# Loads of seven stages moved into the normalisation that runs before each of them

**Profiler page.** The page is one execution under the profiler, slowest core; times in us unless marked ns, Lnnn a source line. Parts: engine busy times, 40 slices in busy tenths (PEclk is TensorE's granted clock), DMA queues, the critical chain, the costliest instruction groups (busy, mean ns, idle before and its releaser), DMA issues. The chain is left out here.

```text
span 4336.6 us, 74135 instructions
## 1 busy us (share of the span) xinstructions
PE 3814.3 (88%) x30090; PEld 1341.2 (31%) x30090; DVE 3390.8 (78%) x3555; ACT 2661.3 (61%) x4847; POOL 404.8 (9%) x315
## 2 busy tenths in 40 slices
PE   5888888688888877799999999999889788888889
PEld 2222223222222232233333333333244322222243
DVE  6999993599999537698888889898411399999455
ACT  2999996269999822245445444544433279999734
POOL 1000000100000015000000000000012200000036
PEclk6999998779999988899999999999989789999989
DMA  2000000110000011000000000000021100000021
GB/s 66 2 5 5 2 5 10 56 19 5 2 5 5 4 37 26 1 6 6 11 6 6 6 11 6 6 11 6 11 83 34 47 7 5 2 5 5 4 76 42
DMA packets 54766, 71.25 MB, mean 16 GB/s; under 512 B 20608, under 2 KB 32529, under 8 KB 53777
## 3 DMA queue, kind: packets, MB, share of 16 engines
q1 hardware_dynamic: 53856, 65.40, 5.6%
q10 hardware_dynamic: 576, 1.18, 0.1%
HBM read 55.41 MB, written 8.00 MB: 15 GB/s over the span
## 5 line engine op out<-in xcount | busy, mean ns | idle before, releaser
L777 DVE TENSOR_REDUCE att_tile_max<-psum 128x2 f32<-128x1024 f32 x1536 | 1745.7, 1211 | 40.6 <-PE psum L625 40.3
L761 ACT ACTIVATE att_probs<-psum 128x512 f32<-128x512 f32 x3072 | 1630.5, 597 | 113.5 <-PE psum L637 77.4
L656 PE MATMUL psum<-att_probs,v_ext 128*32 128x256 f32 x12288 | 984.8, 393 | 29.2 <-ACT att_o_sb L746 29.2
L1268 ACT ACTIVATE att_probs<-psum,exp_scale 128x512 f32<-128x512 f32 x1024 | 619.6, 688 | 574.6 <-PE psum L1165 574.6
L625 PE MATMUL psum<-k_all,q_all 24*128 24x512 f16 x3072 | 627.8, 405 | 248.6 <-DVE att_tile_max L777 186.3
L1287 DVE TENSOR_REDUCE att_tile_max<-psum 128x2 f32<-128x1024 f32 x512 | 626.9, 1224 | 188.0 <-PE psum L1146 179.1
L637 PE MATMUL psum<-q_all,k_all 26*128 26x512 f16 x3072 | 676.3, 388 | 3.7
L1316 DVE TENSOR_TENSOR att_sums<-att_sums,att_probs 128x1024 f32<-128x1024 f32 x448 | 558.7, 1250 | 22.1 <-ACT att_probs L1268 22.1
L1182 PE MATMUL psum<-att_probs,att_v_all 128*64 128x512 f32 x2048 | 495.5, 605 | 0.0
L625 PEld LDWEIGHTS psum<-k_all,q_all 24*128 24x128 f16 x3072 | 145.7, 91 | 931.8 <-DVE att_tile_max L777 841.5
L656 PEld LDWEIGHTS psum<-att_probs,v_ext 128*32 128x32 f32 x12288 | 244.8, 108 | 381.4 <-issue 314.5
(11 more groups left out here) (319 smaller groups left out, 2868.7 us busy)
## 6 DMA issues: line engine op xcount, KB each, us to landing
moe_gate<-gates_dram SPq DMA_DIRECT2D x64, 256.0 KB, 3.3
att_inverse_all<-inv SPq DMA_DIRECT2D x64, 128.0 KB, 2.9
moe_w<-in_l_w SPq DMA_DIRECT2D x24, 256.0 KB, 5.7
k_all<-k SPq DMA_DIRECT2D x36, 96.0 KB
q_all<-q SPq DMA_DIRECT2D x36, 96.0 KB
k<-proj_parts SPq DMA_DIRECT2D x12, 256.0 KB, 2.1
q<-proj_parts SPq DMA_DIRECT2D x12, 256.0 KB, 2.5
att_inverse_all<-inv SPq DMA_DIRECT2D x36, 64.0 KB
```

What stands on the lines that cost most here:

```text
L656: mm = nc.tensor.matmul(psum[32 * j:32 * j + 32, O_BANK, at], v_ext[:, kt, 4 * g + j, :], probs[:, 4 * (s % SLOTS) + j, at], start=kt == 0 ...
L761: nc.scalar.activation(probs[:, 4 * (s % SLOTS) + j, :], psum[:, bank(("score", s, j)), :], ACT.Exp, scale=float(8 ** -0.5) / HALF_SCALE * ...
L777: nc.vector.tensor_reduce(tile_max[:, (p // TT) % 2, j0:j0 + 2, i // CH, i % CH], psum[:, 2 * (n % 2):2 * (n % 2) + 2, :], AX.X, ALU.max). ...
L1268: nc.scalar.activation(probs[:, 4 * (s % SLOTS) + j, :], psum[:, bank(("score", s, j)), :], ACT.Exp, scale=exp_scale).then_inc(ring_taken, 1)
```

**Old kernel.**

- median of 3 runs: 4338.98 us (4338.15 to 4343.28)
- profiled execution: 4338.36 us, its span 4336.6 us
- TensorE matmul busy: 3814.3 us, 88%
- VectorE busy: 3390.8 us, 78%
- ScalarE busy: 2661.3 us, 61%
- GpSimd busy: 404.8 us, 9%
- mean granted TensorE clock: 0.941
- moved by DMA: 71.25 MB, mean 16 GB/s

**Reference program.**

```python
x = x + attn0(layernorm(x)); x = x + ffn0(layernorm(x))   # 16 heads of 8; router + latent + dense 128-512-128
x = x + attn1(layernorm(x)); x = x + ffn1(layernorm(x))   # 16 heads of 8 with rotary tables; dense 128-512-128
x = x + attn2(layernorm(x)); x = x + ffn2(layernorm(x))   # 16 q, 4 kv heads of 64, rotary; 8 experts, gelu, top 2
x = x + attn3(layernorm(x)); x = x + ffn3(layernorm(x))   # 16 heads of 8; 8 experts, swiglu, top 2
```

**Patch.** Four small classes own the weight buffers and their load semaphores: narrow projection (layers 0, 1, 3), wide projection (layer 2), dense layer (layer 1) and experts (layers 2, 3). The object is made before the normalisation, whose SyncE program issues all the loads; the stage that reads the weights takes buffers and semaphores from it. Between normalisation and experts lies the routing stage, whose own loads stay where they were. Each object sits in a context of its own, with one more semaphore clearing and barrier at its end. The feed-forward part of layer 0 and the attention stages keep their loads.

```diff
+class NarrowWeights:
+    def __init__(self, nc, ctx, name, wq, wk, bq, bk, turned, rope):
+        sem = stage_semaphores(nc, ctx, name)
...
+    def load(self, sp):
+        for dst, src in self.loads:
+            sp.dma_start(dst, src).then_inc(self.w_in, 16)
+        for i, src in enumerate(self.biases):
+            sp.dma_start(self.b_row[:, i, :], src.rearrange("p o -> (o p)").partition_broadcast(P)
+                         ).then_inc(self.rows_in, 16)
+        if self.rope is not None:
+            sp.dma_start(self.cos[:, :], self.rope[0]).then_inc(self.tables_in, 16)
+            sp.dma_start(self.sin[:, :], self.rope[1]).then_inc(self.tables_in, 16)
...
+class ExpertWeights:
+    def load(self, sp):
+        w1, b1, w2, b2 = self.arrays
+        sp.dma_start(self.b1[:, :], b1).then_inc(self.b_in, 16)
+        sp.dma_start(self.b2[:, :], b2).then_inc(self.b_in, 16)
+        for e in range(8):
+            sp.dma_start(self.w1[:, e, :], w1[:, e, :]).then_inc(self.w_in[e], 16)
+            sp.dma_start(self.w2[:, e, :, :], w2[:, e, :, :]).then_inc(self.w_in[e], 16)
...
 def normalise(..., next_weights=None):
+        @block.sync
+        def _(sp):
+            if next_weights is not None:
+                next_weights.load(sp)
...
 def normalise_twice(..., next_weights=None):
             sp.dma_start(affine[:, 0:1], gain).then_inc(affine_in, 16)
             if shift is not None:
                 sp.dma_start(affine[:, 1:2], shift).then_inc(affine_in, 16)
+            if next_weights is not None:
+                next_weights.load(sp)
...
 def experts(...):
             sp.dma_start(gates_dram[:, :], gates_t[0:E, :]).then_inc(gates_out, 16)
-            sp.dma_start(b1[:, :], b1_dram).then_inc(b_in, 16)
-            sp.dma_start(b2[:, :], b2_dram).then_inc(b_in, 16)
-            for e in range(E):
-                sp.dma_start(w1[:, e, :], w1_dram[:, e, :]).then_inc(w_in[e], 16)
-                sp.dma_start(w2[:, e, :, :], w2_dram[:, e, :, :]).then_inc(w_in[e], 16)
             sp.wait_ge(gates_out, 16)
...
-            normalise(nc, psum, "norm1f", x, xn, mean_w, pick, 1e-5)
-            mlp(nc, psum, "mlp1", xn, a["l1_w1"], a["l1_b1"], a["l1_w2"], a["l1_b2"], x)
+            with ExitStack() as held:
+                weights = DenseWeights(nc, held, "dense1", a["l1_w1"], a["l1_b1"], a["l1_w2"], a["l1_b2"])
+                normalise(nc, psum, "norm1f", x, xn, mean_w, pick, 1e-5, weights)
+                mlp(nc, psum, "mlp1", xn, weights, x)
...
+            weights = ExpertWeights(nc, held, "experts2", a["l2_w1"], a["l2_b1"], a["l2_w2"], a["l2_b2"], 4)
+            normalise_twice(nc, psum, "norm2f", x, xn, t, mean_w, pick, 1e-5, a["l2_gamma"], a["l2_beta"], weights)
             route(nc, psum, "route2", t, a["l2_gate"], None, 8, gates_t, ident, "probs")
```

More of the change, by code:

```diff
@@ L49, in after, with sb @@
         eng.wait_ge(sem, value)
-def normalise(nc, psum, name, src, dst, mean_w, pick, eps):
+class NarrowWeights:
+    def __init__(self, nc, ctx, name, wq, wk, bq, bk, turned, rope):
+        def sb(n, shape):
+            return ctx.enter_context(nc.sbuf_tensor(f"{name}_{n}", shape, F32))
+        sem = stage_semaphores(nc, ctx, name)
+        self.w = sb("w", [P, 2, P])
+        self.b = sb("b", [P, 2])
+        self.b_row = sb("b_row", [P, 2, P])
+        self.w_in = sem("w_in")
+        self.rows_in = sem("rows_in")
+        self.biases = (bq, bk)
+        self.loads = [(self.w[:, 0, :], wq), (self.w[:, 1, :], wk), (self.b[:, 0:1], bq), (self.b[:, 1:2], bk)]
+        self.rope = rope
+        if rope is not None:
+            self.w_turned = sb("w_turned", [P, 2, P])
+            self.b_turned = sb("b_turned", [P, 2])
+            self.cos = sb("cos", [P, S])
+            self.sin = sb("sin", [P, S])
+            self.tables_in = sem("tables_in")
+            self.loads += [(self.w_turned[:, 0, :], turned[0]), (self.w_turned[:, 1, :], turned[1]),
+                           (self.b_turned[:, 0:1], turned[2]), (self.b_turned[:, 1:2], turned[3])]
+    def load(self, sp):
[7 more added lines that the diff above has]
+            sp.dma_start(self.sin[:, :], self.rope[1]).then_inc(self.tables_in, 16)
@@ new lines, with __init__, sb @@
+class WideWeights:
+    def __init__(self, nc, ctx, name, wq, wk, rope):
+        def sb(n, shape):
+            return ctx.enter_context(nc.sbuf_tensor(f"{name}_{n}", shape, F32))
+        sem = stage_semaphores(nc, ctx, name)
+        self.w = sb("w", [P, 10, P])
+        self.w_turned = sb("w_turned", [P, 10, P])
+        self.cos = sb("cos", [P, S])
+        self.sin = sb("sin", [P, S])
+        self.w_in = sem("w_in")
+        self.tables_in = sem("tables_in")
+        self.wq, self.wk, self.rope = wq, wk, rope
+    def load(self, sp):
+        for dst, src in ((self.w[:, 0:8, :], self.wq[0]), (self.w[:, 8:10, :], self.wk[0]),
+                         (self.w_turned[:, 0:8, :], self.wq[1]), (self.w_turned[:, 8:10, :], self.wk[1])):
+            sp.dma_start(dst, src).then_inc(self.w_in, 16)
+        sp.dma_start(self.cos[:, :], self.rope[0]).then_inc(self.tables_in, 16)
+        sp.dma_start(self.sin[:, :], self.rope[1]).then_inc(self.tables_in, 16)
@@ new lines, with __init__, sb, load @@
+class DenseWeights:
+    def __init__(self, nc, ctx, name, w1, b1, w2, b2):
+        def sb(n, shape):
+            return ctx.enter_context(nc.sbuf_tensor(f"{name}_{n}", shape, F32))
+        sem = stage_semaphores(nc, ctx, name)
+        self.w1 = sb("w1", [P, 4 * P])
+        self.w2 = sb("w2", [P, 4, P])
+        self.b1 = sb("b1", [P, 4])
+        self.b2 = sb("b2", [P, 1])
+        self.w_in = sem("w_in")
+        self.loads = [(self.w1[:, :], w1), (self.w2[:, :, :], w2), (self.b1[:, :], b1), (self.b2[:, :], b2)]
+    def load(self, sp):
+        for dst, src in self.loads:
+            sp.dma_start(dst, src).then_inc(self.w_in, 16)
@@ new lines, with __init__, sb, load @@
+class ExpertWeights:
+    def __init__(self, nc, ctx, name, w1, b1, w2, b2, out_blocks):
+        def sb(n, shape):
+            return ctx.enter_context(nc.sbuf_tensor(f"{name}_{n}", shape, F32))
+        sem = stage_semaphores(nc, ctx, name)
+        self.w1 = sb("w1", [P, 8, 4 * P])
+        self.w2 = sb("w2", [P, 8, out_blocks, P])
+        self.b1 = sb("b1", [P, 32])
+        self.b2 = sb("b2", [8, P])
+        self.b_in = sem("b_in")
+        self.w_in = [sem(f"w_in{e}") for e in range(8)]
+        self.arrays = (w1, b1, w2, b2)
+    def load(self, sp):
+        w1, b1, w2, b2 = self.arrays
[4 more added lines that the diff above has]
+            sp.dma_start(self.w2[:, e, :, :], w2[:, e, :, :]).then_inc(self.w_in[e], 16)
@@ L60, in normalise @@
+def normalise(nc, psum, name, src, dst, mean_w, pick, eps, next_weights=None):
     with ExitStack() as ctx:
@@ L132, in _, with normalise_twice @@
                                             ALU.mult).then_inc(unit_ready, 1)
-def normalise_twice(nc, psum, name, src, first, second, mean_w, pick, eps, gain, shift):
+def normalise_twice(nc, psum, name, src, first, second, mean_w, pick, eps, gain, shift, next_weights=None):
     H = CW // 2
@@ L253, in _, with project_narrow @@
                 multiply(n)
-def project_narrow(nc, psum, name, xn, mean_w, wq, wk, bq, bk, turned, rope, q_dram, k_dram, heads, fresh,
+def project_narrow(nc, psum, name, xn, mean_w, weights, q_dram, k_dram, heads, fresh,
                    k_first_in, q_first_in):
@@ L263, in project_narrow @@
         sem = stage_semaphores(nc, ctx, name)
-        w = sb("w", [P, 2, P])
-        b = sb("b", [P, 2])
-        b_row = sb("b_row", [P, 2, P])
+        w, b, b_row, rope = weights.w, weights.b, weights.b_row, weights.rope
         squares = sb("squares", [P, 2, P])
@@ L277, in project_narrow @@
         parts = sb("parts", [P, 2 * CH, 2, CW], F16)
-        w_in = sem("w_in")
-        rows_in = sem("rows_in")
+        w_in, rows_in = weights.w_in, weights.rows_in
         squares_ready = sem("squares_ready")
@@ L295, in project_narrow @@
         q_all, k_all, v_ext = heads
-        loads = [(w[:, 0, :], wq), (w[:, 1, :], wk), (b[:, 0:1], bq), (b[:, 1:2], bk)]
+        loads = weights.loads
         if rope is not None:
[L298 to L301, removed]
+            w_turned, b_turned, cos, sin = weights.w_turned, weights.b_turned, weights.cos, weights.sin
+            tables_in = weights.tables_in
             by_cos = sb("by_cos", [P, 4, CW])
             by_sin = sb("by_sin", [P, 4, CW])
-            tables_in = sem("tables_in")
-            loads += [(w_turned[:, 0, :], turned[0]), (w_turned[:, 1, :], turned[1]),
-                      (b_turned[:, 0:1], turned[2]), (b_turned[:, 1:2], turned[3])]
         NORM_BANK = 4
@@ L312, in _ @@
         def _(sp):
[L313 to L319, removed]
             def store(n, stored):
@@ L839, in _, with project_wide @@
                                         ALU.mult).then_inc(last_scaled, 1)
```

(75 more changed lines are left out.)

**Estimate beforehand.** Waits for a stage's own loads at barrier-fenced starts were taken as wholly on the path. Removing 36 us and adding 3 us for barriers gave 33 us less: 4306 us, range 4294 to 4322 us.

**Effect.** Run time went down by 0.71%.

The changed kernel takes 4309.55 us (median; 4304.46 to 4310.6) against 4338.56 us for the kernel before on the same chip: a ratio of 0.9929, 95% interval 0.9913 to 0.9945, 29 us or 0.7% less. Its profiled span is 4307.3 us against 4336.6 us.

The account below looks back on a forecast made before the run.

Parts of the forecast that it names:

- The main cause: At seven stage starts: the landing time of each stage's own loads goes, 36 us before 3 us of added barriers.
- The step that failed: Narrow projections of layers 0 and 3: VectorE's waits for the bias rows fall to 2.8 us each, 8.3 us for both.
- The wide projection: Layer 2's projection: TensorE's 9.4 us wait for the squares of the weights keeps about 2.1 us, so 7.3 us go.
- The narrow projection of layer 1: Normalisation and projection of layer 1: a gain of 9.3 us from earlier loads.
- The added barriers: One more semaphore clearing and barrier in each of seven groups: 0.4 us each, 3 us added in all.
- The dense layer and the experts: Layer 1's dense wait of 5.2 us falls by 4.3 us; the expert stages of layers 2 and 3 lose about 6.8 us.
- The rival: Attention stages: a granted clock lower by 1% adds 38 us of TensorE work, about 4350 us; chance of slower 0.02.

**Why the prediction came out where it did.**

**The main cause held.** The gain is the landing time of the loads at seven stage starts. Before, TensorE or VectorE stood at each start for 5 to 10 us until loads issued there had landed; after, no such wait is in the trace. With the loads put back into their stages and all else left as changed, the kernel took 4343.79 us against 4342.0 us for the kernel before on the same chip, so nothing else in the change gives any of the 29 us, to within 4 us. 4306 us were forecast and 4309.55 us measured, within the range of 4294 to 4322 us. That the total came so near is in part luck: 5.2 us too little in two narrow projections and 2.8 us too little in the wide one stand against 2.1 us too much in the third narrow one, and the 3 us that the forecast took off for barriers are already in these measured gains.

**The step that failed: the two narrow projections that preset buffers (layers 0 and 3).** The forecast took the waits for the bias rows, 6.0 and 7.9 us, left 2.8 us of each for the work ahead of the norm, and assumed that all behind it would only move forward, a gain of 8.3 us. It was 3.1 us. GpSimd starts two memsets with the stage, 3.51 and 6.95 us long. Moved forward, VectorE's chain of tiny instructions ran into both: a tensor_scalar of 128x2 took 0.93 us, to the end of the first memset, and the factor of 128x2 took 5.52 and 5.53 us, to the end of the second. In layer 1, which has no memset, each took 0.17 us. The kernel before paid only the tail of the second (2.79 us and 1.88 us on the first of these instructions), because it reached the place later. With the second memset held back until the factors were there the changed kernel took 4300.4 us, and the kernel before, with the same hold, 4336.83 us (4342.0 us without it, on the same chip): 36.4 us apart, and 8.3 us apart in the two stages, where 8.3 us were forecast before the barriers. So the loads were priced about rightly, and what was missed is that the earlier start was partly given back to a collision.

The Trainium skill bears on this. Its page "SBUF — State Buffer", section "Who interferes with whom", says that VectorE and GpSimd share one pair of ports as an exclusive lock, that tensor_scalar is among the instructions that can use it, and that who comes first keeps it for the whole instruction. The trace agrees: 5.52 us, ending within 0.02 us of the memset. The Trainium skill's page "VectorE: DVE Perf Modes", section "Mode 2×_2P — use both read ports for one tensor", asks for an outermost non-unit dimension that is even, or odd and equal in source and destination. The factor of 128x2, with two elements in each partition, meets that and waited. A 128x1 instruction has a single element in each partition and so no such dimension, and it did not wait: written twice in place of the 128x2 one, with no hold on the memset, it took 0.21 us for both, and the kernel took 4297.82 us. VectorE's tensor_tensor with two SBUF inputs was not held either, 0.43 us during a memset; by the Trainium skill, in the same section of "SBUF — State Buffer", it contends only with a GpSimd instruction that reads SBUF, and the memset's row shows no input.

**The wide projection: right wait, smaller gain.** The forecast took 7.3 us off TensorE's wait for the squares of the weights at the start of layer 2's projection. That wait fell from 9.4 to 2.6 us, by 6.8 us. The normalisation with this projection gained only 4.5 us, as the normalisation grew from 15.7 to 18.8 us. The windows of TensorE before (columns: stretch, length, busy, granted clock, DMA share, GB/s), the dense layer and then that normalisation:

```profile
1538.00:1570.00 32.00, 29.98 (x64) 0.93 0.00 1
1570.00:1586.00 16.00, 11.24 (x32) 0.89 0.00 1
```

and after:

```profile
1521.00:1551.00 30.00, 28.16 (x64) 1.00 0.00 1
1552.00:1571.00 19.00, 14.37 (x32) 0.73 0.48 180
```

After, the dense layer ran at a granted clock of 1.00 (2.4 GHz) throughout, and the normalisation behind it was partly at 1.2 GHz; before, the dense layer was slow at its start (its first four products took 3.78 us before and 1.96 us after), and the normalisation kept more of the high clock. TensorE's eight products for the mean in this normalisation take 5.37 us after and 3.67 us before. All three kernels with early loads show 18.8 us for this normalisation, at 0.73; the three with loads in the stage show 15.7, 16.8 and 17.3 us, at 0.89, 0.80 and 0.80, so part of the 3.1 us may belong to the one execution traced. What made the clock fall there was not tested apart. The loads run under this normalisation, and their transfers are not ruled out as a cause; but in the normalisation ahead of layer 1's projection, where loads were moved too, the granted clock was 0.76 after, and 0.70, 0.75 and 0.76 in the three kernels with loads in the stage.

**The narrow projection of layer 1, with its normalisation,** gained 11.4 us and not 9.3 us. 1.0 us of that is the clock: the projection's first two products took 2.07 us in the three kernels with loads in the stage and 1.10 us in the three with early loads. Another 1.1 us is the normalisation, 19.7 us before and 18.5 us after; but with the loads left in their stages two other kernels took 18.8 and 18.5 us for it, so the early loads are not shown to be its cause.

**The added barriers,** one in each of the seven groups, were put at 0.4 us each. Before, at the border from the dense layer to the next normalisation:

```profile
1569.08 0.75 DVE L1441 SCALAR_TENSOR_TENSOR x<-psum,mlp_b,x 128x512 f32<-128x512 f32 x1 [5.45 <-PE psum L1406]
1570.58 3.67 PE L93 MATMUL psum<-x,mean_w 128*128 128x512 f32 x8 [1.54 <-PEq L36]
```

and after:

```profile
1550.61 0.75 DVE L1508 SCALAR_TENSOR_TENSOR x<-psum,dense_b,x 128x512 f32<-128x512 f32 x1 [5.44 <-PE psum L1479]
...
1552.49 5.37 PE L203 MATMUL psum<-x,mean_w 128*128 128x512 f32 x8 [1.92 <-PEq L36]
```

From the end of VectorE's last instruction to TensorE's first it is 0.75 us before and 1.13 us after: 0.38 us more, and by estimate some 2.7 us over seven.

**The dense layer and the experts** came out near the forecast, 4.3 us for 4.3 us and 7.0 us for 6.8 us, with their barriers. In the dense layer TensorE's wait fell by 3.9 us, from 5.2 to 1.2 us, and faster first products made up the rest; the experts' two waits fell from 4.7 and 4.6 us to 1.5 us each. The eighteen issues of an expert stage did hide under the normalisation, and the routing's own load was not delayed: its wait was 3.5 us before and 3.6 us after in layer 2.

**The rival, a lower clock in the attention stages because of shorter pauses between them,** did not come: their sum is 3399.93 us before and 3400.85 us after, at a granted clock of 0.95 and 0.97 in both.

**What to carry to other kernels.**

Where stages are fenced by barriers, issue a stage's loads in the stage before: the groups here gave back 1 to 11 us each, with one more barrier (0.38 us where it was read) already paid. When a wait goes away, look at what other engines do in the stretch that the freed work moves into, and compare the mean time of the same instruction between stages with and without that neighbour: a stall can be booked as busy time. A small tensor_scalar like the 128x2 one here should not meet a long memset on GpSimd when it stands on the critical chain; hold the memset back, or write the instruction one column at a time.

**What the runs showed that was not expected.**

A VectorE tensor_scalar of 128x2 elements took up to 5.53 us beside a GpSimd memset and 0.17 us without it, while reciprocals, reductions, tensor_tensor and 128x1 tensor_scalar kept their times under these memsets (0.15 to 0.43 us). The memset itself kept its 6.92 to 6.96 us in every run. And with the loads moved the granted clock of short stages changed: 1.00 in place of 0.93 in the dense layer, 0.73 in place of 0.89 in the normalisation behind it, which took 3.1 us longer. The cause is open.
